# Norm between the first experts and the state-space part on ScalarE, and the transposes of the second sequence behind two convolution products

## The chip, the cores and the metric

One NeuronCore of a Trainium2 chip runs the whole kernel as one launch. The metric is the device time of that launch in microseconds. Each kernel is measured as the median of several runs. Beside it stands one profiled execution, from which all rows are taken.

## What is computed

The input is four sequences of 512 tokens with 128 channels. Four layers follow one another, each a residual step on a layer norm without weights: causal attention with relative positions, a choice among eight experts, a state-space part, and the experts again.

```python
x = x + attention(layernorm(x))
x = x + ffn(layernorm(x))          # the first experts
x = x + state_space(layernorm(x))  # the norm in question stands ahead of this
x = x + ffn(layernorm(x))          # the experts again

def layernorm(x):
    return (x - mean(x)) / sqrt(var(x) + 1e-5)

def ffn(x):                        # x itself is added to what the chosen expert gives
    chosen = argmax(x @ gate_w.T)
    return x + expert_w[chosen] @ x

def state_space(u):
    z, xBC, dt = split(u @ W_in)             # 256, 512 and 32 columns
    dt = softplus(dt + dt_bias)
    x, B, C = split(silu(causal_conv4(xBC))) # four taps along the tokens, for each channel
    y = ssd(x * dt, -exp(A_log) * dt, B, C)  # chunks of 64, decays exp(sums of A * dt)
    return norm(y * silu(z)) @ W_out
```

## The kernel before

Attention comes first, for all four sequences. Then `mix` runs the other three layers for two pairs of sequences, one pair after the other (`for g in range(G)`, with `G = 2`). A pair holds two sequences (`b` is 0 or 1), each as four tiles of 128 tokens (`NT = 4`), so eight tiles (`GT = 8`).

All engines run a program written out by hand, in order, and wait for one another on counting semaphores. No planner reorders anything: what is written behind a waiting instruction of an engine waits with it.

The stage of the change, for one pair:

- **First experts.** TensorE multiplies each tile with eight expert matrices into PSUM banks 2 to 7 (`experts`). VectorE adds them to `res` with the choice as weight, 24 instructions for a sequence in three turns of eight (`add_experts`); ScalarE and GpSimd take the remaining terms (`weigh`, `add_weighed`).
- **Norm.** VectorE takes mean and variance of each tile of `res` (`norm_stats`), ScalarE the root (`deviation`), VectorE the reciprocal and then `(res - mean) * rs` for four tiles (`norm_apply`). For the first sequence the statistics come ahead of the 24 instructions of the second sequence's experts and `norm_apply` behind them. For the second sequence both stand behind them.
- **Transposes.** TensorE turns the four normalized tiles of a sequence (`turn(1, b)`), ScalarE copies them to `xnT` (`turned_copy`). GpSimd adds the output bias to `res` once the tiles are normalized (`out_bias`).
- **Convolution.** Eight rows of 128 channels, `j` from 0 to 7, four for each sequence. For six rows (`by_vector`: 0, 1, 2, 4, 5, 6) TensorE makes one product (`conv_in`, two matmul instructions), ScalarE writes the last tap with bias and scale (`last_tap`), and VectorE adds three taps (`tap`). Rows 3 and 7 (`by_tensor`) are four-tap products on TensorE. `conv_in` for `by_tensor` waits for all gates. The first two products use banks 2 and 3, which the experts used before.
- **Step sizes.** TensorE makes raw step sizes for each sequence (`dt_raw`). VectorE adds the bias (`dt_step` 0 and 1) and takes the absolute value (step 2). ScalarE takes Exp of it. VectorE then runs a series (step 3 and on) that ends in `dt` and `dA`. The loop over `j` on VectorE has steps 0 to 2 behind row 0's taps and the series behind row 1's.
- **ScalarE's order.** `deviation(1, 0)`, `turned_copy(1, 0)`, `deviation(1, 1)`, `last_tap(0)`, `turned_copy(1, 1)`, `last_tap(1)`, Exp, the four gates Silu(z), then in a loop from `j = 2`: `last_tap(j)`, `silu(j - 2)` and the parts of the sums.
- **Sums and decays.** TensorE sums `dA` over the tokens of a chunk (`sums_turned`), ScalarE and VectorE split the sums into three bfloat16 parts (`sum_high`, `sum_rest`, `sum_middle`, `sum_low`), SyncE stores them to DRAM and loads them as rows, and TensorE's first decay product (`log_decay(0)`) waits for those rows.

Of the kernel before, what the change touches and what calls it, by code (L numbers as in the profile page):

```python
# [16 lines left out]
ALU = mybir.AluOpType  # L17
ACT = mybir.ActivationFunctionType
AX = mybir.AxisListType

P = 128
NB, N, D = 4, 512, 128
NT = N // P
# [23 lines left out]
GB = NB // G  # L47
GT = GB * NT
# [711 lines left out]
def mix(nc, sem, psum, bank, cst, ident, eps, ones, o_all, x_all, w, w_ok, cum_parts, out):  # L760
# [6 lines left out]
    LNS, FFNS, TURNED = 2, 2, 3  # L767
# [19 lines left out]
    with ExitStack() as mem:  # L787
        def tmp(name, shape, dt=fp32):
            return mem.enter_context(nc.sbuf_tensor(name, shape, dt))
# [10 lines left out]
        stats, mv = tmp("c_stats", [P, GT, 6]), tmp("c_mv", [P, GT, 2])  # L800
        sd, rs = tmp("c_sd", [P, GT]), tmp("c_rs", [P, GT])
        xn, xnT = tmp("c_xn", [P, GT, D]), tmp("c_xnT", [P, GB, N])
# [36 lines left out]
        st_ok, mv_ok, sd_ok, rs_ok, xn_ok = (sem("c_stats_done"), sem("c_mean_var"), sem("c_deviation"),  # L839
                                             sem("c_scale"), sem("c_normed"))  # L840
        t_ok, tc_ok = sem("c_turned_ok"), sem("c_turned_copied")
        sc_ok, arg_ok, base_ok, ex_ok, acc_ok = (sem("c_gate_scores"), sem("c_argmax_step"), sem("c_norm_added"),
# [57 lines left out]
        with nc.Block() as block:  # L900
# [32 lines left out]
            def _(pool):  # L933
# [10 lines left out]
                for g in range(G):  # L944
                    def base(f, b):

                        tiles = slice(b * NT, (b + 1) * NT)
                        if f == 0:
                            pool.wait_ge(x0_ok, (g * GB + b + 1) * NT)
                            pool.wait_ge(out_ok[b], g * 16 + 16)  # L950
                            mine = bass.ds(g * GT + b * NT, NT)
                            nc.gpsimd.tensor_tensor(res[:, tiles, :], x_all[:, mine, :], xn[:, tiles, :], ALU.add).then_inc(base_ok, 1)
                            return
                        pool.wait_ge(xn_ok, ((g * LNS + 1) * GB + b + 1) * NT)
                        nc.gpsimd.tensor_tensor(res[:, tiles, :], res[:, tiles, :], xn[:, tiles, :], ALU.add).then_inc(base_ok, 1)
# [13 lines left out]
                    def out_bias(b):  # L969

                        tiles = slice(b * NT, (b + 1) * NT)
                        pool.wait_ge(xn_ok, (g * LNS * GB + b + 1) * NT)
                        nc.gpsimd.tensor_tensor(res[:, tiles, :], res[:, tiles, :], w.bo[:, :].unsqueeze(1).to_broadcast([P, NT, D]),
                                                ALU.add).then_inc(ba_ok, 1)
# [45 lines left out]
            def _(dve):  # L1020
# [44 lines left out]
                for g in range(G):  # L1065
# [9 lines left out]
                    def norm_apply(k, b):  # L1075
# [4 lines left out]
                        for n in range(b * NT, (b + 1) * NT):  # L1080
                            nc.vector.tensor_scalar(xn[:, n, :], res[:, n, :], mv[:, n, 0:1], rs[:, n:n + 1],  # L1081
                                                    ALU.subtract, ALU.mult).then_inc(xn_ok, 1)

                    def argmax(f, b):

# [13 lines left out]

                    def add_experts(f, b):  # L1100
                        q = (g * FFNS + f) * GB + b
                        dve.wait_ge(arg_ok, q * 5 + 5)
                        dve.wait_ge(base_ok, q + 1)
                        for turn, (k, tiles) in enumerate(TURNS):
                            for e in range(E // 2):
# [17 lines left out]
                    norm_stats(1, 0)  # L1123
                    add_experts(0, 1)
                    norm_apply(1, 0)
                    dve.wait_ge(acc_ok, (g * FFNS * GB + 2) * TERMS_B)
                    norm_stats(1, 1)
                    norm_apply(1, 1)

# [72 lines left out]
                    for j in range(J):  # L1202
# [3 lines left out]
                        if j == 0:  # L1206
                            for i in range(DT_ABS):
                                dt_step(i)
                        if j == 1:
                            for i in range(DT_ABS, DT_STEPS):  # L1210
                                dt_step(i)
# [127 lines left out]
            def _(act):  # L1339
# [23 lines left out]
                for g in range(G):  # L1363
# [46 lines left out]
                    def last_tap(j):  # L1410
# [4 lines left out]
                                             scale=w.cw[:, r, TAPS - 1:TAPS]).then_inc(tap_ok, 1)  # L1415

                    deviation(1, 0)
                    turned_copy(1, 0)
                    deviation(1, 1)
                    last_tap(0)  # L1420
                    turned_copy(1, 1)
                    last_tap(1)
                    act.wait_ge(dts_ok, g * DT_STEPS + DT_ABS)
# [92 lines left out]
            def _(pe):  # L1516
# [25 lines left out]
                for g in range(G):  # L1542
                    def turn(k, b):
                        if k == 0:
                            pe.wait_ge(x0_ok, (g * GB + b + 1) * NT)
                        else:
                            pe.wait_ge(xn_ok, ((g * LNS + k - 1) * GB + b + 1) * NT)
                        for t in range(NT):
                            last = nc.tensor.transpose(bank[b][:, t * P:(t + 1) * P], xn[:, b * NT + t, :], ident)  # L1549
                        last.then_inc(t_ok, 1)  # L1550
# [101 lines left out]
                    pe.wait_ge(wn_ok, WN_STEPS)  # L1652
                    pe.wait_ge(tc_ok, (g * TURNED + 1) * GB + 1)
                    conv_in(0)
                    turn(1, 1)
                    dt_raw(0)
                    conv_in(1)
                    pe.wait_ge(tc_ok, (g * TURNED + 1) * GB + 2)
                    dt_raw(1)
# [184 lines left out]
```

## Time and profile before

| | us |
|---|---|
| median of 3 runs | 628.63 |
| lowest and highest run | 623.13, 629.12 |
| profiled execution | 628.88 |
| its span, first to last instruction | 627.1 |
| VectorE busy in it | 448.8 (72%) |
| TensorE busy in it | 527.9 (84%) |
| ScalarE busy in it | 342.1 (55%) |

The stage described above is passed twice in that execution, once for each pair. In the rows, times are microseconds from the span's start unless they are marked ns, L1138 is line 1138 of the kernel before, PE is TensorE, DVE VectorE and ACT ScalarE, `<-` in brackets names what ended an idle time, and a granted clock of 1.00 is 2.4 GHz, 0.50 is 1.2 GHz.

### The profile page before, as it was taken

The numbers are of one execution on the slowest core, as the hardware profiler recorded it, in microseconds if no ns is written. First come the engines' busy times: TensorE is split into PE (matmuls) and PEld (weight loads), VectorE is DVE, ScalarE is ACT, GpSimd is POOL, SyncE is SP. The second block draws the span as 40 slices with busy tenths as digits, with TensorE's granted clock in tenths as the row PEclk, the third lists the DMA queues.
The fourth block names the chain that finished last, engine by engine and source line by source line (L and its number), as shares of the span: only waits on it lengthen the run. The fifth ranks groups of instructions, "written<-read, shape, count | busy, mean of one in ns | idle before, by whom it ended". The sixth has DMA issues, their size and how long they took to land. (4 is left out here: it accounts for less than half of the span.)

```text
span 627.1 us, 20784 instructions
## 1 busy us (share of the span) xinstructions
PE 527.9 (84%) x7916; PEld 346.2 (55%) x7916; DVE 448.8 (72%) x1671; ACT 342.1 (55%) x739; POOL 194.0 (31%) x169
## 2 busy tenths in 40 slices
PE   3525999999999999999997696879969968789695
PEld 2313666666666666666664653446645435456462
DVE  6522777777677777777775458888867788889767
ACT  2522666666667666666665522777721525687323
POOL 4016232333332222333300513026812430068322
PEclk9966999999999999999999787999988989999969
DMA  7974433344444433344400800010000100100001
GB/s 205 271 221 128 102 95 93 91 114 122 122 116 109 111 90 100 87 120 122 122 5 2 247 6 0 1 33 8 3 2 1 33 1 1 25 15 4 1 2 34
DMA packets 40302, 46.50 MB, mean 74 GB/s; under 512 B 7104, under 2 KB 31936, under 8 KB 40256
## 3 DMA queue, kind: packets, MB, share of 16 engines
q1 hardware_dynamic: 40256, 45.88, 27.7%
q8 instruction: 29, 0.48, 0.3%
q14 instruction: 17, 0.14, 0.1%
HBM read 38.66 MB, written 7.21 MB: 73 GB/s over the span
## 5 line engine op out<-in xcount | busy, mean ns | idle before, releaser
L680 PE MATMUL psum<-rel,qd 128*32 128x256 f32 (+9 forms) x2048 | 126.3, 348 | 19.0 <-DMA qs<-q_parts 18.7
L518 POOL TENSOR_TENSOR qd<-qr,cst 128x512 f32<-128x512 f32 (+1 forms) x32 | 76.2, 2381 | 185.5 <-DMA qr<-q_late 164.7
L720 PE MATMUL psum<-cst,pr 128*128 128x128 f32 x640 | 98.3, 284 | 0.4 <-ACT pr L625 0.4
L634 ACT ACTIVATE pt<-psum 128x128 f32<-128x128 f32 (+3 forms) x128 | 55.7, 435 | 70.1 <-PE psum L720 67.1
L720 PEld LDWEIGHTS psum<-cst,pr 128*128 128x128 f32 x640 | 67.7, 140 | 27.9 <-issue 24.2
L583 DVE COPY pt<-psum 128x128 f32<-128x128 f32 (+3 forms) x128 | 62.4, 487 | 19.6 <-PE psum L720 18.6
L577 DVE TENSOR_REDUCE negm<-psum 128x1 f32<-128x32 f32 (+9 forms) x160 | 52.6, 340 | 32.8 <-PE psum L699 23.6
L680 PEld LDWEIGHTS psum<-rel,qd 128*32 128x32 f32 x2048 | 45.7, 111 | 49.0 <-issue 19.1
L693 PE MATMUL psum<-ks,qs 96*32 96x32 bf16 (+15 forms) x1024 | 68.8, 283 | 0.0
L625 ACT ACTIVATE pr<-pr,negm 128x352 f32<-128x352 f32 (+2 forms) x96 | 59.1, 647 | 8.6 <-DVE negm L565 8.5
L628 ACT ACTIVATE pr<-psum,negm 128x32 f32<-128x32 f32 (+9 forms) x160 | 56.0, 404 | 13.7 <-DVE negm L577 12.9
L1570 PE MATMUL psum<-ex_sb,c_xnT 128*128 128x512 f32 x128 | 60.8, 625 | 2.9 <-DVE res L1114 2.5
L1114 DVE SCALAR_TENSOR_TENSOR res<-psum,onehot,res 128x128 f32<-128x128 f32 x192 | 51.9, 342 | 11.8 <-PE psum L1570 7.1
L734 PE MATMUL psum<-pt,vh 128*32 128x128 f32 x1280 | 48.2, 276 | 6.1 <-ACT pt L634 5.3
L565 DVE CUSTOM_DVE_ANT_0 pr<-psum,rr,negl 128x288 f32<-128x288 f32 x96 | 47.9, 512 | 2.1
L1570 PEld LDWEIGHTS psum<-ex_sb,c_xnT 128*128 128x128 f32 x128 | 24.9, 203 | 33.1 <-issue 23.4
L989 POOL TENSOR_TENSOR lm<-lm,gm 128x1024 f32<-128x1024 f32 x16 | 37.7, 2357 | 16.0 <-ACT lm L1456 16.0
L641 ACT ACTIVATE rr<-psum 128x512 f32<-128x512 f32 x48 | 28.7, 597 | 22.6 <-PE psum L680 22.6
L734 PEld LDWEIGHTS psum<-pt,vh 128*32 128x32 f32 x1280 | 32.3, 109 | 14.1 <-DVE pt L583 13.7
L693 PEld LDWEIGHTS psum<-ks,qs 96*32 96x32 bf16 x1024 | 30.6, 99 | 16.1 <-issue 0.2
L1381 ACT ACTIVATE weighed<-psum,onehot 128x128 f32<-128x128 f32 x64 | 17.4, 382 | 28.5 <-PE psum L1570 15.9
L699 PE MATMUL psum<-mneg,msel 128*32 128x32 bf16 x640 | 32.2, 181 | 0.0
(189 smaller groups left out, 886.0 us busy)
## 6 DMA issues: line engine op xcount, KB each, us to landing
qr<-q_late SPq DMA_DIRECT2D x16, 768.0 KB, 6.7
rel<-in_relx SPq DMA_DIRECT2D x16, 272.0 KB, 6.8
qr<-q_late SPq DMA_DIRECT2D x16, 256.0 KB, 4.1
q_parts<-qpt SPq DMA_DIRECT2D x12, 256.0 KB, 4.7
qs<-q_parts SPq DMA_DIRECT2D x16, 192.0 KB
cum_l<-in_head_sel SPq DMA_DIRECT2D x8, 384.0 KB, 7.4
qs<-q_parts SPq DMA_DIRECT2D x16, 128.0 KB
k_parts<-kpt SPq DMA_DIRECT2D x12, 128.0 KB, 5.0
```

The lines of the kernel that those rows point to most:

```text
L518: nc.gpsimd.tensor_tensor(qd[i][:, blocks, :].rearrange("p k (b a) -> p b k a", a=QB), qr[i][:, :, :].rearrange("p b (k a) -> p b k a", a= ...
L577: nc.vector.tensor_reduce(negm[:, m % STEPS:m % STEPS + 1], s_bank[m % S_BANKS][:, 0:(n + 1) * TQ], AX.X, ALU.max, negate=True).then_inc(m ...
L583: nc.vector.tensor_copy(pt[t][:, :, r, :], t_bank[m % T_BANKS][:, 0:(t + 1) * P].rearrange("p (j m) -> p j m", m=P)).then_inc(ev[0], 1)
L625: nc.scalar.activation(pr[n][:, 0:(n + 1) * TQ], pr[n][:, 0:(n + 1) * TQ], ACT.Exp, bias=negm[:, m % STEPS:m % STEPS + 1], scale=-1.0).the ...
L628: nc.scalar.activation(pr[n][:, 0:(n + 1) * TQ], s_bank[m % S_BANKS][:, 0:(n + 1) * TQ], ACT.Exp, bias=negm[:, m % STEPS:m % STEPS + 1]).t ...
L634: nc.scalar.activation(pt[t][:, :, r, :], t_bank[m % T_BANKS][:, 0:(t + 1) * P].rearrange("p (j m) -> p j m", m=P), ACT.Copy).then_inc(ev[ ...
L680: last = nc.tensor.matmul(to[row:row + 32, 0:hi - lo], qd[i][:, first // QB, 32 * c:32 * c + 32], rel[i][:, N - first + lo:N - first + hi] ...
L693: last = nc.tensor.matmul(s[row:row + 32, 0:w], qs[i][:, c, 2 * first:2 * first + 2 * QB], ks[i][:, c, 0:w], start=n >= WIDE, stop=n >= WI ...
L720: last = nc.tensor.transpose(t_bank[m % T_BANKS][:, j * P:(j + 1) * P], pr[n][:, j * P:(j + 1) * P], ident)
L734: last = nc.tensor.matmul(o_bank[VW * b:VW * b + VW, t * P:(t + 1) * P], vh[i][:, b * NT + j, :], keys[:, :, place(b), :], start=(j == 0), ...
L1114: nc.vector.scalar_tensor_tensor(out=res[:, n, :], in0=bank[2 + u % EX_BANKS][:, e * D:(e + 1) * D], scalar=onehot[:, n, k * E // 2 + e:k ...
L1570: nc.tensor.matmul(bank[2 + u % EX_BANKS], tile(n), w.ex[:, 4 * k:4 * k + 4, :].rearrange("p e d -> p (e d)"), start=True, stop=True).then ...
```

## The change

Five things change, in `mix` alone:

- The norm ahead of the state-space part is applied by ScalarE (`norm_apply` on ScalarE, activation Identity with `scale = rs` and `bias = off`). VectorE makes `rs` and `off = -mean * rs` (`norm_scale`). The norm ahead of the last experts stays on VectorE.
- For the first sequence `norm_scale` stands between the first and the second turn of the second sequence's 24 expert instructions, and ScalarE's activations come ahead of `turned_copy(1, 0)`.
- TensorE's first convolution product waits for the second turn of those expert instructions (it reuses their bank) in place of the norm. The transposes of the second sequence move behind `conv_in(0)`, `dt_raw(0)` and `conv_in(1)`.
- On ScalarE `norm_apply(1)` stands between `last_tap(0)` and `last_tap(1)`, and `turned_copy(1, 1)` behind `last_tap(1)`.
- On VectorE step 0 of the step sizes stays behind row 0's taps, steps 1 and 2 stand behind row 1's, and the series behind row 2's.

```diff
-                        pool.wait_ge(xn_ok, (g * LNS * GB + b + 1) * NT)
+                        pool.wait_ge(xs_ok, (g * GB + b + 1) * NT)
                         nc.gpsimd.tensor_tensor(res[:, tiles, :], res[:, tiles, :], w.bo[:, :].unsqueeze(1).to_broadcast([P, NT, D]),
...
+                    def norm_scale(b):
+                        e = g * LNS * GB + b
+                        dve.wait_ge(sd_ok, e + 1)
+                        nc.vector.reciprocal(rs[:, b * NT:(b + 1) * NT], sd[:, b * NT:(b + 1) * NT]).then_inc(rs_ok, 1)
+                        dve.wait_ge(rs_ok, e + 1)
+                        nc.vector.scalar_tensor_tensor(out=off[:, b * NT:(b + 1) * NT], in0=mv[:, b * NT:(b + 1) * NT, 0], scalar=-1.0,
+                                                       in1=rs[:, b * NT:(b + 1) * NT], op0=ALU.mult, op1=ALU.mult).then_inc(sh_ok, 1)
...
                     norm_stats(1, 0)
-                    add_experts(0, 1)
-                    norm_apply(1, 0)
+                    add_experts(0, 1, (0,))
+                    norm_scale(0)
+                    add_experts(0, 1, (1, 2))
                     dve.wait_ge(acc_ok, (g * FFNS * GB + 2) * TERMS_B)
                     norm_stats(1, 1)
-                    norm_apply(1, 1)
+                    norm_scale(1)
...
                         if j == 0:
-                            for i in range(DT_ABS):
+                            dt_step(0)
+                        if j == 1:
+                            for i in range(1, DT_ABS):
                                 dt_step(i)
-                        if j == 1:
+                        if j == 2:
                             for i in range(DT_ABS, DT_STEPS):
                                 dt_step(i)
...
+                    def norm_apply(b):
+                        act.wait_ge(sh_ok, g * GB + b + 1)
+                        for n in range(b * NT, (b + 1) * NT):
+                            nc.scalar.activation(xn[:, n, :], res[:, n, :], ACT.Identity, bias=off[:, n:n + 1], scale=rs[:, n:n + 1]).then_inc(xs_ok, 1)
+
                     deviation(1, 0)
+                    norm_apply(0)
                     turned_copy(1, 0)
                     deviation(1, 1)
                     last_tap(0)
+                    norm_apply(1)
+                    last_tap(1)
                     turned_copy(1, 1)
-                    last_tap(1)
...
                     turn(1, 0)
                     pe.wait_ge(wn_ok, WN_STEPS)
                     pe.wait_ge(tc_ok, (g * TURNED + 1) * GB + 1)
+                    pe.wait_ge(acc_ok, g * FFNS * GB * TERMS_B + unit_read(3 * NT + 1)[1])
                     conv_in(0)
-                    turn(1, 1)
                     dt_raw(0)
                     conv_in(1)
+                    turn(1, 1)
                     pe.wait_ge(tc_ok, (g * TURNED + 1) * GB + 2)
                     dt_raw(1)
```

## Rows read from the trace of the kernel before

**Rows 1.** Chain of waits, 505 to 560 us: start, length, what

```profile
515.84 0.60 ACT c_xnT L1371
...
525.19 0.30 DVE xd L1172
...
531.77 0.44 DVE dA L1188
...
532.25 1.07 PE psum L1610 x8
...
536.38 0.69 DVE cum_k L1148
...
547.74 1.02 PE psum L1696 x4
```

**Rows 2.** Timeline of VectorE, same stretch: start, length, line, operation [idle before, releaser]

```profile
507.04 6.36 DVE L1114 SCALAR_TENSOR_TENSOR res<-psum,onehot,res 128x128 f32<-128x128 f32 x24
...
513.52 1.11 DVE L1081 TENSOR_SCALAR c_xn<-res,c_mv,c_rs 128x128 f32<-128x128 f32 x4
...
515.55 0.28 DVE L1073 BATCH_NORM_AGGREGATE c_mv<-c_stats 128x2 f32<-128x6 f32 x3
...
519.48 2.32 DVE L1138 SCALAR_TENSOR_TENSOR xbc<-psum,cw_sb,xbc 128x511 f32<-128x511 f32 x3 [1.50 <-ACT xbc L1414]
...
522.63 0.42 DVE L1169 SCALAR_TENSOR_TENSOR xd<-xd 128x256 f32<-128x256 f32 x1
...
532.11 2.31 DVE L1138 SCALAR_TENSOR_TENSOR xbc<-psum,cw_sb,xbc 128x511 f32<-128x511 f32 x3
```

**Rows 3.** Timeline of ScalarE, same stretch

```profile
516.34 0.29 ACT L1367 ACTIVATE c_sd<-c_mv,eps 128x4 f32<-128x4 f32 x1
...
522.29 1.28 ACT L1424 ACT_TABLE_LOAD   x1
523.58 0.42 ACT L1424 ACTIVATE xd<-xd 128x256 f32<-128x256 f32 x1
...
527.99 0.78 ACT L1414 ACTIVATE xbc<-psum,cb_sb,cw_sb 128x512 f32<-128x512 f32 x1 [0.26 <-PE psum L1596]
...
534.41 0.77 ACT L1414 ACTIVATE xbc<-psum,cb_sb,cw_sb 128x512 f32<-128x512 f32 x1
```

**Rows 4.** Timeline of TensorE, same stretch

```profile
514.69 1.11 PE L1549 MATMUL psum<-cst,c_xn 128*128 128x128 f32 x4 [3.75 <-DVE c_xn L1081]
516.58 2.05 PE L1596 MATMUL psum<-c_xnT,win_sb 128*128 128x512 f32 x2 [0.78 <-ACT c_xnT L1371]
...
521.29 0.97 PE L1602 MATMUL psum<-win_sb,c_xnT 128*128 128x32 f32 x8
522.10 2.84 PE L1625 MATMUL psum<-win_sb,c_xnT 128*128 128x256 f32 x12
...
527.79 3.68 PE L1589 MATMUL psum<-c_xnT,taps_sb 128*128 128x512 f32 x8
...
540.47 1.12 PE L1596 MATMUL psum<-c_xnT,win_sb 128*128 128x512 f32 x2 [1.51 <-DVE xbc L1138]
```

**Rows 5.** Chain of waits, 300 to 627 us, pieces of other places

```profile
357.51 1.65 ACT c_xn L1355 x4
...
402.18 1.07 PE psum L1610 x8
...
459.21 2.06 PE psum L1795 x16
...
470.67 3.61 PE psum L1795 x16
```

**Rows 6.** Line L1042, whole span: duration ns min/median/max, starts, forms

```profile
L1042 DVE SCALAR_TENSOR_TENSOR first_offset<-first_mv,first_rs x6: 161/162/665, 354.3 to 616.3; 128x4 f32<-128x4 f32 x6
```

**Rows 7.** Stretches: length, busy us of PE, PEld, DVE, ACT, POOL, granted clock, DMA

```profile
512.90:514.70 1.80, 0.01 (x1) 0.01 (x1) 1.76 (x8) 0.00 (x0) 0.00 (x0) 0.52 0.00 0
...
518.60:519.50 0.90, 0.90 (x7) 0.90 (x6) 0.02 (x1) 0.78 (x1) 0.73 (x1) 0.50 0.00 0
```

More of the change, by code:

```diff
@@ L800, in mix @@
         stats, mv = tmp("c_stats", [P, GT, 6]), tmp("c_mv", [P, GT, 2])
-        sd, rs = tmp("c_sd", [P, GT]), tmp("c_rs", [P, GT])
+        sd, rs, off = tmp("c_sd", [P, GT]), tmp("c_rs", [P, GT]), tmp("c_offset", [P, GT])
         xn, xnT = tmp("c_xn", [P, GT, D]), tmp("c_xnT", [P, GB, N])
@@ L840, in mix @@
                                              sem("c_scale"), sem("c_normed"))
+        sh_ok, xs_ok = sem("c_shift"), sem("c_normed_by_scalar")
         t_ok, tc_ok = sem("c_turned_ok"), sem("c_turned_copied")
@@ L953, in base @@
                             return
-                        pool.wait_ge(xn_ok, ((g * LNS + 1) * GB + b + 1) * NT)
+                        pool.wait_ge(xn_ok, (g * GB + b + 1) * NT)
                         nc.gpsimd.tensor_tensor(res[:, tiles, :], res[:, tiles, :], xn[:, tiles, :], ALU.add).then_inc(base_ok, 1)
@@ L1098, in argmax, with add_experts @@
                         nc.vector.tensor_tensor(onehot[:, mine, :], key[:, mine, :], best[:, mine].unsqueeze(2).to_broadcast([P, NT, E]), ALU.is_equal).then_inc(arg_ok, 1)
-                    def add_experts(f, b):
+                    def add_experts(f, b, turns=(0, 1, 2)):
                         q = (g * FFNS + f) * GB + b
@@ L1103, in add_experts @@
                         dve.wait_ge(base_ok, q + 1)
-                        for turn, (k, tiles) in enumerate(TURNS):
+                        for turn in turns:
+                            k, tiles = TURNS[turn]
                             for e in range(E // 2):
@@ L1546, in turn @@
                         else:
-                            pe.wait_ge(xn_ok, ((g * LNS + k - 1) * GB + b + 1) * NT)
+                            pe.wait_ge(xs_ok if k == 1 else xn_ok, (g * GB + b + 1) * NT)
                         for t in range(NT):
```

## The prediction

> **What bounds the kernel now.** I read four views, in this order, and I follow the second pair of sequences throughout. The first pair does the same work 130.1 us earlier (its cumulative sums start at 402.18, those of the second at 532.25) [rows 1, 5], so what one pair loses or gains counts twice.
>
> First the chain of waits over the stretch after the first experts [rows 1]. The reader is to see that this stretch is serial. The copy of the transposed tokens ends at 516.44, the long row of small VectorE steps that make the step sizes starts at 525.19 and ends with `dA` at 532.21, TensorE starts on `dA` 0.04 later, the low part of the sums is ready at 537.07, and the first decay product waits for its rows from DRAM until 547.74. From `dA` to that product there are 15.5 us without a gap that VectorE or ScalarE could give back.
>
> Second, VectorE's timeline [rows 2]: which of its work is the path. It adds 24 expert terms in 6.36 us, normalizes four tiles in 1.11, takes the second sequence's statistics until 515.83, and then stands idle for 1.50 before the first convolution row at 519.48 (three taps, 2.32). The absolute value that ends the first three step-size instructions is ready at 522.63 + 0.42 = 523.05. Here is the point that matters later: between 525.19 and 532.21 VectorE runs the step-size series without waiting, and the third convolution row (`tap(2)`, 532.11, 2.31) comes behind it.
>
> Third, ScalarE's timeline [rows 3]: its order is fixed, and `last_tap(2)`, on which `tap(2)` waits, stands far back in it. Behind a table load (1.28), Exp at 523.58, another table load and four gates, it runs at 527.99 and ends at 528.77, that is 5.2 us after Exp has begun. Today that costs nothing, because VectorE is busy with the series until 532.2.
>
> Fourth, TensorE's timeline and its granted clock [rows 4, 7]. After 3.75 us without work the engine is at 0.50 (1.2 GHz), and it still is at 518.60 to 519.50. The convolution product of two matmuls takes 2.05 there, and 1.12 at full clock; it ran in 1.12 at 540.47 although TensorE had been idle for 1.51 before it.
>
> **The change part by part.** Four things change per pair.
>
> (a) VectorE loses the eight normalizing instructions (two times 1.11 us) [rows 2] and gets two offset instructions (162 ns each in the only like row [rows 6]). ScalarE gets eight activations with scale and offset; four such took 1.65 us [rows 5]. The reciprocal and the offset of the first sequence go between the first eight and the last sixteen expert terms, about 0.2 us each with their start; its activations, transposes and copy then lie beside those sixteen terms (about 4.2 of the 6.36 us), which is their cover. Without it their 1.65 + 1.13 + 0.60 us would stand on the path. The transposes are four matmuls, 1.11 to 1.13 at the low clock [rows 4].
>
> The Trainium skill, "ScalarE: Activation LUTs", section "Rules for kernel authors", advises against this part: it gives additions and multiplications to VectorE and not to ScalarE. The trace agrees on the price, 1.65 against 1.11; by the rule alone the sum is rival C, and by the rows the price is covered.
>
> (b) The first convolution product no longer waits for VectorE's normalizing. Expert terms: 513.4 as now plus 0.4 for the two inserted instructions, 513.8. Statistics of the second sequence: from 513.52 + 1.11 = 514.63 to 515.83 they took 1.2, so until 515.0. Deviation 0.29 [rows 3], until 515.3. `last_tap(0)` is queued behind that deviation; it takes 0.78 (the row of `last_tap(2)`), until 516.1. Its product is ready by then at either clock: the first copy is done near 513.1, and 513.1 + 2.05 = 515.15. So the first row of taps starts at 516.1 where it started at 519.48: a gain of 3.4 us.
>
> (c) The second sequence's normalizing, transposes and copy stand behind two convolution products. Offset at 515.7, activations from 516.1 to 517.75, then `last_tap(1)` until 518.5; transposes until 518.9, copy until 519.5, step-size products (0.97) until 520.5. VectorE: taps 516.1 + 2.3 = 518.4, one step-size instruction (at most 0.3, like the one at 525.19 on twice the columns), second row of taps from 518.7 to 521.0, then 0.3 + 0.42 until 521.75. Both new waits, `last_tap(1)` behind the activations and the products behind the copy, are ready 0.2 and 0.5 us before VectorE asks. Exp therefore starts at 521.75 where it started at 523.58: of 3.4 us gained 1.8 are left. GpSimd's output bias now waits for ScalarE's activations; it has nothing else to do until the decays, which come far behind.
>
> (d) The step-size series is moved behind `tap(2)`. This is the term that decides. `tap(2)` waits for `last_tap(2)`, and that still stands behind Exp, a table load and four gates: 521.75 + 5.2 = 526.95. VectorE has nothing else in its queue after 521.75, so it stands idle for 5.2 us. Then three taps, 2.3, until 529.25, and the series, 532.21 - 525.19 = 7.0, until 536.25. `dA` was ready at 532.2, so it is 4.0 us later. Queued behind it are everything VectorE still has in this stage and the sums on TensorE, for which the DMAs of the decay rows wait.
>
> What goes with `tap(2)` comes out from behind `dA`, and I looked whether that returns its 2.3 us. It does not: the middle part of the sums starts on ScalarE behind `last_tap(4)`, which began at 534.41, 2.2 us behind `dA`, and that one waits for a product on TensorE, not for `tap(2)`. So the rest of the stage moves as a block.
>
> (e) A consequence that no line of the change names: TensorE's idle time. Its four-tap product (3.68 us, begun at 527.79 when the last gate was done) now ends near 529.7, and the sums wait for `dA` until 536.25: 6.6 us without work. 3.75 us were enough for the half clock [rows 4, 7], so I take the sums at 1.2 GHz. Sixteen 128 x 128 products of one line took 2.06 at one place and 3.61 at another [rows 5], 1.55 more, so the eight of the sums lose about 0.8. The convolution product behind them loses 2.05 - 1.12 = 0.9. `last_tap(4)` waits for both, so the middle part starts 1.7 us later. The bounds are 0, if the clock holds, and this 1.7.
>
> The Trainium skill, "TensorE: Matmul & The Clock Gate", Part 1, says that the throttled clock is the default, which activity releases. By it the products behind the pause are slow and the sum is 640.3; with a clock that holds it is 636.9. The trace's granted clock agrees with the rule.
>
> **The sum.** Per pair 4.0 + 1.7 = 5.7, for two pairs 11.4. The profiled execution took 628.88 us (its span is 627.1, with 1.8 around it), 0.25 above the median of 628.63. 628.9 + 11.4 = 640.3, call it **640**.
>
> **Rivals.**
>
> A, the forecast: `dA` late and the sums at half clock, 640.
>
> B: `dA` late, clock holds. For: a pause of 1.51 us did no harm. Against: the pause is four times as long. Two times 4.0: 636.9.
>
> C: the lateness of `dA` is hidden, and only the dearer normalizing is left, four groups at 1.65 - 1.11 = 0.54: 628.9 + 2.2 = 631. For: VectorE has 2.3 us less behind `dA`. Against: the block behind `dA` is ordered by ScalarE and DMA [rows 1].
>
> D, the other side: the earlier start carries through to the end. Its place is VectorE's wait ahead of `tap(2)`. Exp is 1.8 us earlier, and if the whole stage followed it, two times 1.8 would be gained: 625.2. The point from which it decides: `last_tap(2)` must be done by 532.2 - 7.0 - 2.3 = 522.9 for `dA` to be no later than now. Exp alone ends at about 522.2, and one table load takes 1.28. For it speaks only that VectorE has less work; against it is ScalarE's order.
>
> E: TensorE is at the low clock during the gate products too. Twelve of sixteen took 2.84 at full clock [rows 4]; at half they end near 526.8 and the last four near 528.7, the convolution product near 530.7, and `last_tap(2)` near 531.5, 4.5 later than above: 640.3 + 9 = 649. Against: TensorE's pauses ahead of them are now under 2 us.
>
> **How the numbers follow.** A 0.57, B 0.18, C 0.10, D 0.07, E 0.08. The likeliest is A, so 640. The range has to hold A and B, with about half a per cent of spread below B, and reaches above A to the half of the way to E, as a part of the gates may be slow: 633 to 646, with 0.76 to 0.8 of the chance. One per cent, about what a measurement of this kernel can tell from no change, is 6.3 us: 622.3 to 634.9. Faster by over 1%: part of D, 0.05. Slower by over 1%: A, E and most of B, 0.78. Within 1%: C and what is left of B and D, 0.17.
>
> **What would show it.** Right: in the profile after, VectorE's idle time ahead of the third row of taps is about 5 us and released by ScalarE's `xbc`; the first row of taps starts about 3.4 us sooner after the expert terms; `dA` ends about 22.5 us behind the end of the expert terms, where it was 18.8; TensorE's sums have over 6 us idle ahead of them and a granted clock of 0.5. Wrong: no idle time ahead of `tap(2)` (then D or C), sums at clock 1.0 (B), gate products of twice the length (E), or a first decay product that starts at the same distance from the expert terms as now (C).

## The result and the profile after

The kernel after takes 643.18 us (641.81 to 643.67) where the one before took 628.59 beside it (623.13 to 629.12): a ratio of 1.023 with an interval of 1.0189 to 1.0271, so slower; whether by more than 2%, the interval leaves open. The forecast was 640, 11.4 us above the profiled execution; 14.6 us between the medians came. The profiled execution took 643.67, its span is 641.9 against 627.1.

The table measures each pair from the start of the second sequence's expert terms on VectorE (t0), so that what lies ahead of the stage drops out. "Low part" is the end of the first low part of the sums on VectorE, "first decay" the start of the first decay product. A cell has the first and the second pair, in us.

| stretch | before | after | longer by |
|---|---|---|---|
| t0 to the first row of taps | 12.44, 12.44 | 9.00, 9.00 | -3.44, -3.44 |
| t0 to Exp | 16.87, 16.54 | 15.04, 14.43 | -1.83, -2.11 |
| t0 to the end of `dA` | 25.48, 25.16 | 30.36, 29.13 | 4.88, 3.97 |
| end of `dA` to the low part | 4.87, 4.87 | 6.67, 6.67 | 1.80, 1.80 |
| low part to the first decay | 10.71, 10.68 | 11.47, 11.47 | 0.76, 0.79 |
| t0 to the first decay | 41.06, 40.70 | 48.50, 47.27 | 7.44, 6.57 |

The last line holds 14.0 of the 14.8 us by which the span grew. The other 0.8 lies ahead of the first pair's t0 (0.5) and behind the second pair's first decay product (0.25). So the loss is in this stage, twice.

The chain of waits of the kernel after, for the same stretch as [rows 1] (start, length, engine, what, line):

```profile
523.98 1.55 ACT c_xn L1433 x4
...
528.06 5.15 PE psum L1645 x16
...
534.11 0.79 ACT xbc L1427
534.92 0.76 DVE xbc L1149
...
537.47 1.76 DVE xd L1185
...
543.72 0.44 DVE dA L1199
544.20 1.92 PE psum L1630 x8
...
555.47 4.99 PE psum L1609 x8
...
560.94 1.30 DVE xd L1165 x2
562.28 1.04 PE psum L1717 x4
```

Before, the step-size series ran on VectorE from 525.19 to `dA` without waiting [rows 1, 2]. Now the chain goes through sixteen gate products (5.15), a convolution product, `last_tap(2)` (534.11) and the row of taps (534.92) before the long part of the series can begin at 537.47. Behind `dA` the sums take 1.92 where they took 1.07, and ahead of the first decay product the chain now has a four-tap product of 4.99 at 555.47, where [rows 1] end with a wait for DRAM.

VectorE's timeline after (start, length, line, operation, in brackets the idle time before it and its releaser), to be held against [rows 2]; the first line belongs to the first pair:

```profile
398.32 2.32 DVE L1149 SCALAR_TENSOR_TENSOR xbc<-psum,cw_sb,xbc 128x511 f32<-128x511 f32 x3 [6.13 <-ACT xbc L1427]
...
515.01 2.13 DVE L1124 SCALAR_TENSOR_TENSOR res<-psum,onehot,res 128x128 f32<-128x128 f32 x8
...
517.44 4.22 DVE L1124 SCALAR_TENSOR_TENSOR res<-psum,onehot,res 128x128 f32<-128x128 f32 x16
...
524.01 2.32 DVE L1149 SCALAR_TENSOR_TENSOR xbc<-psum,cw_sb,xbc 128x511 f32<-128x511 f32 x3 [0.29 <-ACT xbc L1427]
...
534.92 2.31 DVE L1149 SCALAR_TENSOR_TENSOR xbc<-psum,cw_sb,xbc 128x511 f32<-128x511 f32 x3 [5.51 <-ACT xbc L1427]
...
543.72 0.43 DVE L1199 TENSOR_TENSOR dA<-dt,a_sb 128x256 f32<-128x256 f32 x1
```

The first row of taps comes 2.35 us behind the expert terms (524.01 against 517.44 + 4.22), where it was 6.08. Ahead of `tap(2)` VectorE stands idle for 5.51 us, 6.13 in the first pair.

ScalarE's timeline after, against [rows 3]:

```profile
529.44 0.42 ACT L1444 ACTIVATE xd<-xd 128x256 f32<-128x256 f32 x1 [1.28 <-DVE xd L1180]
529.88 1.28 ACT L1412 ACT_TABLE_LOAD   x1
...
534.11 0.78 ACT L1427 ACTIVATE xbc<-psum,cb_sb,cw_sb 128x512 f32<-128x512 f32 x1 [0.26 <-PE psum L1616]
```

Exp, a table load, the gates, and only then `last_tap(2)`, 5.45 us from the start of Exp to its end. That is the wait of VectorE above.

TensorE's timeline after, against [rows 4]; the first two lines belong to the first pair:

```profile
387.74 1.06 PE L1569 MATMUL psum<-cst,c_xn 128*128 128x128 f32 x4 [2.14 <-ACT c_xn L1433]
389.49 1.92 PE L1622 MATMUL psum<-win_sb,c_xnT 128*128 128x32 f32 x8 [0.69 <-ACT c_xnT L1384]
...
525.57 0.66 PE L1569 MATMUL psum<-cst,c_xn 128*128 128x128 f32 x4 [2.13 <-ACT c_xn L1433]
526.91 1.15 PE L1622 MATMUL psum<-win_sb,c_xnT 128*128 128x32 f32 x8 [0.69 <-ACT c_xnT L1384]
...
544.20 1.92 PE L1630 MATMUL psum<-cst,dA 128*32 128x128 f32 x8 [6.61 <-DVE dA L1199]
546.04 2.08 PE L1616 MATMUL psum<-c_xnT,win_sb 128*128 128x512 f32 x2
...
554.22 1.25 PE L1616 MATMUL psum<-c_xnT,win_sb 128*128 128x512 f32 x2 [2.19 <-DVE xbc L1149]
555.27 5.20 PE L1609 MATMUL psum<-c_xnT,taps_sb 128*128 128x512 f32 x8
```

And the stretches with the granted clock (columns as in [rows 7]; the clock is the third number from the right):

```profile
388.90:391.40 2.50, 1.91 (x9) 1.91 (x10) 1.95 (x3) 1.82 (x2) 0.14 (x1) 0.50 0.00 0
...
524.50:525.60 1.10, 0.03 (x1) 0.03 (x1) 1.03 (x3) 1.10 (x4) 0.01 (x1) 1.00 0.00 0
...
544.20:546.10 1.90, 1.90 (x9) 1.30 (x9) 0.00 (x0) 0.00 (x0) 0.00 (x0) 0.50 0.00 0
...
555.40:558.00 2.60, 2.60 (x5) 1.05 (x4) 2.49 (x5) 1.30 (x2) 0.00 (x0) 0.50 0.13 31
```

TensorE falls to 0.50 (1.2 GHz) at three places: behind the pause of 6.61 ahead of the sums, in the four-tap product behind a pause of 2.19 (5.20 us where the first one of the stage takes 3.68 [rows 4]), and, in the first pair alone, behind the pause of 2.14 ahead of the second sequence's transposes. In the second pair nearly the same pause, 2.13, left it at 1.00.

### The profile page after: what moved, and what is told of

Its sections match the earlier page's. It is cut to its first block and busy times, and to the rows that moved or that the text cites. A ratio compares the mean times of both kernels' runs of the same rounds, so it can differ in the third digit from the quotient of the medians.

```text
span 641.9 us, 20790 instructions
## 1 busy us (share of the span) xinstructions
PE 535.0 (83%) x7916; PEld 348.1 (54%) x7916; DVE 445.4 (69%) x1659; ACT 348.6 (54%) x755; POOL 194.3 (30%) x169
## 5 line engine op out<-in xcount | busy, mean ns | idle before, releaser
L628 ACT ACTIVATE pr<-psum,negm 128x32 f32<-128x32 f32 (+9 forms) x160 | 56.0, 404 | 14.8 <-DVE negm L577 14.0
L641 ACT ACTIVATE rr<-psum 128x512 f32<-128x512 f32 x48 | 28.7, 597 | 22.6 <-PE psum L680 22.6
L1149 DVE SCALAR_TENSOR_TENSOR xbc<-psum,cw_sb,xbc 128x511 f32<-128x511 f32 (+2 forms) x36 | 26.7, 746 | 13.1 <-ACT xbc L1427 12.2
```

The costliest lines, as they stand in the source:

```text
L628: nc.scalar.activation(pr[n][:, 0:(n + 1) * TQ], s_bank[m % S_BANKS][:, 0:(n + 1) * TQ], ACT.Exp, bias=negm[:, m % STEPS:m % STEPS + 1]).t ...
```

## The experiments

The theory: the series behind `tap(2)` makes the whole loss, through ScalarE's order and through TensorE's clock. The rivals: the dearer normalizing on ScalarE costs, or the moved transposes do, or something that no line of the change names.

**One part undone: the series ahead of `tap(2)` again.**

```diff
                         if j == 1:
-                            for i in range(1, DT_ABS):
-                                dt_step(i)
-                        if j == 2:
-                            for i in range(DT_ABS, DT_STEPS):
+                            for i in range(1, DT_STEPS):
                                 dt_step(i)
```

> The changed kernel with one part undone: the step-size series stands behind the second row of taps again, as before the change; everything else of the change stays. Theory 1 (the place of the series decides): VectorE goes on with the series as soon as Exp is done. Exp starts 14.4 us behind the start of the second sequence's expert terms in the changed kernel (16.5 before), so dA is ready about 21.9 behind it, where it was 25.2 before the change and 29.15 after it. TensorE's sums then queue behind its four-tap product for about 0.5. Gain against the kernel before about 3 us per pair: 622 to 624. No idle time of 5 us ahead of the third row of taps, and a granted clock of 1.0 in the sums. Theory 2 (the normalizing on ScalarE is what costs, or the new order of the transposes): the series does not matter, and the kernel stays above 635. Theory 3 (any reordering of VectorE's queue here is hidden, the DMA chain decides): 628 to 629.

Measured: 628.13 us, ratio to the kernel before 1.0002 (0.9972 to 1.0033). The whole loss goes away with this one part. The first theory's 622 to 624 did not come, though: the gain that the earlier start should have left doesn't show in the time. VectorE's timeline of this kernel, then TensorE's:

```profile
505.83 2.13 DVE L1124 SCALAR_TENSOR_TENSOR res<-psum,onehot,res 128x128 f32<-128x128 f32 x8
...
528.03 0.43 DVE L1199 TENSOR_TENSOR dA<-dt,a_sb 128x256 f32<-128x256 f32 x1
```

```profile
525.70 3.68 PE L1606 MATMUL psum<-c_xnT,taps_sb 128*128 128x512 f32 x8
529.31 1.06 PE L1627 MATMUL psum<-cst,dA 128*32 128x128 f32 x8
...
545.43 1.02 PE L1714 MATMUL psum<-cum_l,cum_s 96*128 96x512 bf16 x4 [2.04 <-DMA cum_l<-cum_parts]
546.96 1.12 PE L1664 MATMUL psum<-xbc 128*64 128x64 f32 x16
```

`dA` ends 22.0 and 22.6 us behind t0, 3.5 and 2.5 earlier than before. Three things take that back. The sums start 0.54 and 0.86 behind `dA` (0.06 before), as they are now queued behind the four-tap product that ends at 529.38. From the low part to the first decay product it is 11.28 and 11.31 where it was 10.7, released by DMA. And the pause of 2.04 ahead of that product leaves TensorE at a lower clock behind it; the same stretch of this kernel and of the kernel before:

```profile
545.40:549.00 3.60, 3.56 (x29) 2.75 (x30) 0.87 (x2) 3.20 (x6) 1.00 (x2) 0.67 0.07 23
```

```profile
547.70:551.00 3.30, 3.26 (x32) 2.21 (x32) 1.65 (x4) 3.29 (x6) 0.94 (x2) 1.00 0.07 16
```

The first pair's decay product to the second pair's t0 takes 90.20 instead of 89.33, and from the second pair's to the end of the span it is 80.3 instead of 79.3. So about 1 us more per pair is given back behind the stage.

**One part alone: only the series moved, in the kernel before.**

```diff
-                        if j == 1:
+                        if j == 2:
                             for i in range(DT_ABS, DT_STEPS):
                                 dt_step(i)
```

> The kernel before with one part of the change alone: the step-size series stands behind the third row of taps. Theory 1: the third row waits for ScalarE until 528.8 of the old time line, then 2.3 and 7.0, so dA is ready near 538.1 instead of 532.2, 5.9 later; TensorE's sums stand behind a pause of over 6 us and run at the half clock, and the rest of the stage loses about 2.6 as it did in the changed kernel. 8.5 per pair, 645 to 646. Theory 2 (the other parts cost the time): under 635.

Measured: 647.07 us, ratio 1.0318 (1.0256 to 1.038); the profiled execution, at 643.49, is the lowest of four. TensorE's timeline of this kernel:

```profile
545.23 1.92 PE L1610 MATMUL psum<-cst,dA 128*32 128x128 f32 x8 [6.61 <-DVE dA L1188]
...
562.37 1.02 PE L1696 MATMUL psum<-cum_l,cum_s 96*128 96x512 bf16 x4 [1.26 <-DMA cum_l<-cum_parts]
```

The same pause of 6.61 and the same slow sums as after the whole change, with `dA` 30.57 and 31.22 behind t0. The series alone makes the whole loss. Whether the other parts give some of it back is not shown, as this interval overlaps that of the whole change. From the low part to the first decay it is 10.80 and 10.51 here, as before: the loss between those two points does not come with the series.

**The normalizing alone, with the old order of transposes and series.**

```diff
-                    last_tap(1)
                     turned_copy(1, 1)
+                    last_tap(1)
...
                     conv_in(0)
+                    turn(1, 1)
                     dt_raw(0)
                     conv_in(1)
-                    turn(1, 1)
```

The step-size loops stand as in the kernel before too.

> The changed kernel with only the norm's move kept: ScalarE applies the norm, VectorE makes scale and offset between the expert terms, but the transposes of the second sequence stand between the first convolution product and the first step-size products again, ScalarE copies them ahead of its second last tap, and VectorE's step-size instructions are in the old order. Theory 1: the first row of taps starts 3.4 us earlier as in the changed kernel, but the first convolution product's lead is lost behind the second sequence's transposes, so the step sizes of the second sequence come last: Exp about 1 us earlier than before, dA 0.3 to 1 earlier per pair: 626.5 to 628.5. Theory 2 (the norm on ScalarE is what costs): above 631.

Measured: 635.12 us, ratio 1.0094 (1.0061 to 1.0126). TensorE's timeline of this kernel, then VectorE's:

```profile
522.02 1.12 PE L1567 MATMUL psum<-cst,c_xn 128*128 128x128 f32 x4 [3.89 <-ACT c_xn L1431]
522.93 1.75 PE L1620 MATMUL psum<-win_sb,c_xnT 128*128 128x32 f32 x8
```

```profile
524.72 0.29 DVE L1177 TENSOR_TENSOR xd<-psum,dtb_sb 128x128 f32<-128x128 f32 x1 [1.94 <-PE psum L1620]
...
528.13 0.29 DVE L1177 TENSOR_TENSOR xd<-psum,dtb_sb 128x128 f32<-128x128 f32 x1 [3.12 <-PE psum L1620]
```

Neither theory holds as it stood: the time is above the second one's 631, and yet the taps start 9.0 us behind t0, as the first one said. But with the transposes ahead TensorE waits 3.89 for ScalarE's normalized tiles, works on at half clock, and VectorE waits 1.94 and 3.12 for the step-size products. Exp is 0.6 and 0.9 later than before, `dA` 1.1 and 1.4. So the transposes' place behind two convolution products, with the orders on ScalarE and VectorE that go with it, is what turns the early taps into an early Exp.

**`last_tap(2)` and its product ahead of Exp and the gates.** The series stays behind `tap(2)`; only the place in ScalarE's order changes.

```diff
                     turned_copy(1, 1)
+                    last_tap(2)
                     act.wait_ge(dts_ok, g * DT_STEPS + DT_ABS)
...
                     for j in range(2, J):
-                        if j in by_vector:
+                        if j > 2 and j in by_vector:
                             last_tap(j)
```

On TensorE `conv_in(2)` goes ahead of the gate products accordingly.

> The changed kernel with the series left behind the third row of taps, but ScalarE's last tap of that row and TensorE's product for it stand ahead of Exp and the gates. Theory 1 (it is the place of that tap in ScalarE's queue that makes VectorE wait): the third row of taps starts within 1 us of the end of the first three step-size instructions, dA is ready about 24 us behind the start of the expert terms (25.2 before, 29.15 in the changed kernel), the pause ahead of the sums falls under 2 us and the half clock with it: 626 to 628. Theory 2 (the series is delayed by something else than that wait, as the amount of work ahead of it): above 637.

Measured: 633.26 us (627.56 to 636.26), ratio 1.0087 (1.0056 to 1.0119), where 626 to 628 were expected; the profiled execution, at 629.28, lies at the low end. VectorE's timeline of it:

```profile
522.30 2.32 DVE L1149 SCALAR_TENSOR_TENSOR xbc<-psum,cw_sb,xbc 128x511 f32<-128x511 f32 x3 [1.12 <-ACT xbc L1427]
...
531.10 0.43 DVE L1199 TENSOR_TENSOR dA<-dt,a_sb 128x256 f32<-128x256 f32 x1
```

The wait ahead of `tap(2)` is 1.71 and 1.12, and `dA` ends 25.35 and 24.75 behind t0, no later than before. So the wait is made by the place of `last_tap(2)` in ScalarE's queue and not by the series' new place as such. From t0 to the first decay it is 0.4 us longer than before in each pair, with 11.3 to 11.5 behind the low part. In the second pair the second four-tap product took 4.82 behind a pause of 1.87, and VectorE's `xd` came last ahead of the first decay product, as in the kernel after. What else keeps the median 5.6 us above the kernel before, this trace does not show.

**The pause ahead of the sums filled.** Seven products whose result nobody reads, behind the four-tap product on TensorE; the rest is the kernel after.

```diff
+                    def fill(n):
+                        for _ in range(n):
+                            nc.tensor.matmul(bank[1], w.win[:, DI:DI + P], xnT[:, 0, :], start=True, stop=True)
...
                         if j == 3:
+                            fill(7)
                             pe.wait_ge(dts_ok, g * DT_STEPS + DT_STEPS)
```

> The changed kernel with work for TensorE in its pause ahead of the sums: seven convolution products (two matmuls each) into a free bank whose result nobody reads, behind the four-tap product and ahead of the wait for dA. dA is not moved. If the half clock after the pause costs what the prediction says (1.7 to 1.8 us per pair ahead of the middle part of the sums), the eight matmuls of the sums take 1.06 instead of 1.92, the product behind them 1.1 instead of 2.02, and the kernel is 3 to 4 us faster than the changed one: 639 to 640. If the clock lies off the path or does not answer to such work, 643. If the products themselves are in the way of the sums: above 644.

Measured: 639.89 us, ratio 1.0179 (1.011 to 1.0248). TensorE's timeline:

```profile
543.12 1.06 PE L1634 MATMUL psum<-cst,dA 128*32 128x128 f32 x8 [0.60 <-DVE dA L1199]
...
552.30 3.59 PE L1609 MATMUL psum<-c_xnT,taps_sb 128*128 128x512 f32 x8
...
559.24 1.02 PE L1722 MATMUL psum<-cum_l,cum_s 96*128 96x512 bf16 x4 [2.05 <-DMA cum_l<-cum_parts]
```

With `dA` as late as ever (30.0 in both pairs) the sums take 1.06 and the product 1.12 again, and from `dA` to the low part it is 4.87, as before the change. That settles the 1.8 us per pair between `dA` and the low part: they are the clock behind the pause. The second four-tap product is at 3.59 too, and yet the first decay product comes 11.47 and 11.31 behind the low part, now released by DMA with 2.05 of idle time.

**A second fill,** `fill(1)` ahead of the last convolution row (`j == 6`), on top of the first.

> As the last, and one more such product ahead of the last convolution row, where the changed kernel's TensorE pauses for 2.2 us and its second four-tap product then takes 5.2 instead of 3.6. If that second fall of the clock is the loss that the prediction did not have, the second four-tap product takes 3.6 again and the kernel is 1 to 2 us faster than the last one: 638. If DMA of the decay rows ends the stage all the same: as the last one, within 0.5.

Measured: 638.22 us, ratio 1.0158 (1.009 to 1.0226), not to be told from the run above. It decides nothing, since the four-tap product that it was to speed up was already at 3.59 there. Low part to first decay: 11.31 and 11.70.

So something else makes those 0.7 us, in every kernel with the new normalizing and not in the one with the series alone. All of these kernels have a new tile of 32 bytes per partition, `c_offset`, which shifts every tile behind it. The runs that follow look at addresses. `cum_k`, which the stores of the sums read, begins at byte 113920 of its partition before, a multiple of 256, and at 113952 after; the tiles that the decay rows are loaded into (`cum_s`, `cum_l`) move by 32 bytes as well.

**A tile of 32 bytes that nothing uses, in the kernel before.**

```diff
         sd, rs = tmp("c_sd", [P, GT]), tmp("c_rs", [P, GT])
+        unused = tmp("c_unused", [P, GT])
```

> The kernel before with an unused tile of 32 bytes per partition at the place where the change puts its offset tile; all tiles behind it, those of the decay rows among them, lie 32 bytes higher, as in the changed kernel, and no instruction differs. Theory 1 (addresses): all kernels with the offset tile took 11.3 to 11.5 us from the low part of the sums to the first decay product where those without it took 10.5 to 10.8; here it is 11.3 to 11.5 too, TensorE's idle time ahead of that product is about 2.0 instead of 1.4, and some of the products behind it run at the half clock: 630 to 632. Theory 2 (the longer way comes from the change's order of work): 10.7, and 628.

Measured: 632.20 us against 628.63, ratio 1.0055 (1.0023 to 1.0087). TensorE's timeline, then the DMAs in the chain of waits between the low part and the first decay product, in the kernel before and in this one:

```profile
548.75 1.02 PE L1697 MATMUL psum<-cum_l,cum_s 96*128 96x512 bf16 x4 [2.07 <-DMA cum_l<-cum_parts]
```

```profile
537.09 1.67 DMA cum_parts<-cum_k
...
545.13 2.48 DMA cum_l<-cum_parts
```

```profile
537.44 1.68 DMA cum_parts<-cum_k
...
545.49 3.12 DMA cum_l<-cum_parts
```

Low part to first decay: 11.42 and 11.34, with not one instruction changed. The chain shows where. The store of the first sequence's sums lands as fast as before, and SyncE issues the loads as fast; the longer piece is the last load, 3.12 from issue to landing instead of 2.48. Beside that load the store of the second sequence's sums is in flight, issued 0.1 us behind it, and it lands later too, in 2.6 to 2.7 us where it took 1.9 to 2.0.

These are 1.4 us in the two pairs together. The other half of the first theory did not come: behind the pauses of 2.15 and 2.07 ahead of the decay products the granted clock is 1.00. Where the rest of the 3.6 lies, this trace, at 629.84 near the low end, does not show.

**The series back, and the new tile at 64 bytes.** The first experiment with `tmp("c_offset", [P, 2 * GT])`.

> The changed kernel with the series back behind the second row of taps, as in the first experiment, and the offset tile made 64 bytes instead of 32, so that the tiles behind it lie 64 bytes higher than before the change. The first experiment gained 3.6 us in the two stages but gave 1.9 back behind them, where products ran at the half clock after an idle time of 2.0. Theory 1 (addresses): 10.7 from the low part to the first decay product, 0.6 less per pair than there, and no half clock behind it: 622 to 624. Theory 2: as the first experiment, 627 to 628.

Measured: 626.63 us, ratio 0.9967 (0.9933 to 1.0001). `dA` at 22.62 and 22.63, low part to first decay 11.31 and 11.16. The first theory's 10.7 and 622 to 624 did not come: 64 bytes do not help.

**The kernel after, with the tile at 64 bytes.**

> The changed kernel with nothing but its offset tile made 64 bytes instead of 32. If the addresses are part of what the prediction missed, it is faster by up to the 0.6 us per pair that the DMA takes: 641.5 to 642.5. But in the changed kernel the first decay product was released by VectorE behind a four-tap product at the half clock and not by DMA, so it may as well stay within 0.5 of the changed kernel, 643.

Measured: 642.03 us, ratio 1.0207 (1.0152 to 1.0262). `dA` at 29.15 and low part to first decay 11.47 in both pairs: 64 bytes change nothing here either. `cum_k` is then at a multiple of 64, not of 256.

**The series back, 64 bytes, and one unread product ahead of the second transposes,** so that TensorE's pause there is shorter:

```diff
                     conv_in(1)
+                    nc.tensor.matmul(bank[1], w.win[:, DI:DI + P], xnT[:, 0, :], start=True, stop=True)
                     turn(1, 1)
```

> The second of these kernels with one convolution product more on TensorE, into a free bank whose result nobody reads, ahead of the second sequence's transposes, where TensorE is idle for 2.1 us in the changed kernel and the clock fell in one pair and not in the other. If that matters, Exp starts 14.4 us behind the start of the expert terms in both pairs (it was 15.0 to 15.1 where the clock had fallen) and the kernel gains 0.5 to 1 us on the second: 621 to 623. If the product is in the way of the transposes: no gain or a loss of up to 1.

Measured: 626.04 us, ratio 0.9951 (0.992 to 0.9983). Exp is at 14.43 in both pairs and `dA` at 21.95 and 21.96; without the product Exp stood at 15.1 and `dA` at 22.6 in both pairs of the run with the series back and 64 bytes, and in the second pair of the first experiment. The pause ahead of the transposes is 1.27 and 1.28 with it. The 621 to 623 that were expected did not come, and the interval overlaps that of the run without the product.

**The same with the tile at 256 bytes,** `tmp("c_offset", [P, 8 * GT])`.

> As the last of the four kernels before (series back behind the second row of taps, one unread product ahead of the second sequence's transposes), with the offset tile made 256 bytes instead of 64. The shift of 64 bytes had left 11.2 to 11.5 us from the low part of the sums to the first decay product. The decay tiles of the kernel before start at a multiple of 256 bytes, and here they do again. If the DMAs answer to that: 10.5 to 10.8 as in the kernel before, 0.6 to 0.7 less per pair: 623.5 to 625. If it is the mere shift or something else of the change: 11.2 to 11.5 and 626.

Measured: 624.31 us against 628.52, ratio 0.9915 (0.9882 to 0.9949), which beats both kernels. VectorE's timeline and TensorE's:

```profile
506.18 2.13 DVE L1124 SCALAR_TENSOR_TENSOR res<-psum,onehot,res 128x128 f32<-128x128 f32 x8
...
527.71 0.42 DVE L1199 TENSOR_TENSOR dA<-dt,a_sb 128x256 f32<-128x256 f32 x1
```

```profile
544.01 1.02 PE L1715 MATMUL psum<-cum_l,cum_s 96*128 96x512 bf16 x4 [1.24 <-DMA cum_l<-cum_parts]
545.40 0.69 PE L1664 MATMUL psum<-xbc 128*64 128x64 f32 x16
```

Low part to first decay 10.55 and 10.51, the pause ahead of the decay products 1.29 and 1.24 where the first experiment had 2.02 and 2.04, and the products behind it at 0.69 instead of 1.12. From t0 to the first decay: 37.86 and 37.83, 3.2 and 2.9 less than before.

**An unused tile of 256 bytes, in the kernel before.**

> The kernel before with the unused tile made 256 bytes instead of 32. If the start at a multiple of 256 bytes is what counts: 10.5 to 10.8 us from the low part of the sums to the first decay product and no loss, 628 to 629, where the unused tile of 32 bytes gave 632. If any shift of the tiles costs: 11.3 and 631 to 632.

Measured: 628.87 us against 628.52, ratio 1.001 (0.9982 to 1.0038). Its TensorE timeline:

```profile
547.44 1.02 PE L1697 MATMUL psum<-cum_l,cum_s 96*128 96x512 bf16 x4 [1.32 <-DMA cum_l<-cum_parts]
```

10.50 and 10.58 behind the low part: of the shifts tried (32, 64 and 256 bytes) the one that keeps to multiples of 256 leaves the way short and costs nothing.

## Why the prediction was right or wrong

The time fell inside the range and the mechanism of the likeliest case came, but two steps missed, both on the low side: a pause of TensorE taken as under 2 us, and a tail taken as moving as a block. The upper end of the range is not what its own words give, as half of the way from A to E is 644.7 and not 646; the measured 643.18 lies below both.

**Step (a), the normalizing covered: held.** Four activations took 1.64, of which 1.55 lie on the chain. The advice cited from the Trainium skill, "ScalarE: Activation LUTs", section "Rules for kernel authors", against additions and multiplications on ScalarE agrees with the price, as 1.64 is more than VectorE's 1.11 [rows 2]. The kernel of 624.31 us keeps that normalizing and is faster than the one before. With the old order of transposes and series, where TensorE waits for the second sequence's normalizing, the kernel was 0.9% slower; in the kernel before, an unused tile of the size of the new one cost 0.55%.

**Step (b), 3.4 us: 3.44 in both pairs.** The prediction's reading of VectorE ahead of the first row of taps leaves out the second sequence's normalizing, 1.11 from 516.87; no term of the sum rests on that.

**Step (c), Exp 1.8 us earlier: 1.83 and 2.11.** What else stood there of TensorE, "pauses ahead of them are now under 2 us" (under rival E), failed: the pause ahead of the second transposes was 2.14 and 2.13. In the first pair the clock fell in it, transposes and step-size products took 1.06 and 1.92 instead of 0.66 and 1.15, and `tap(2)` came later (21.14 behind t0 against 19.91). That is rival E in small, and it makes 0.9 of the 14.0 us: `dA` is 4.88 later there in place of the forecast 4.0.

**Step (d), `dA` 4.0 later: 3.97 in the second pair.** VectorE's idle time was 5.51 against the 5.2 forecast. The kernel with the series put back has no such loss, and the one with `last_tap(2)` put ahead has a wait of 1.1 to 1.7 in its place. So the forecast's cause is shown: the wait is ScalarE's order.

**The last sentence of (d), "the rest of the stage moves as a block", failed.** From the low part to the first decay it is 0.76 and 0.79 longer, 1.55 us that were forecast at nothing. Two causes lie over one another there. The pause of 2.19 ahead of the last convolution row, 1.51 before [rows 4], is followed by a four-tap product of 5.20 instead of 3.59, which makes `xd` late. And the DMAs behind the decay rows take some 0.7 longer with the tiles at their new addresses. The second alone is enough to give 11.3 to 11.5: the run with the pause ahead of the sums filled has the fast four-tap product and still 11.31 to 11.47, the unused tile 11.34 to 11.42. That the slow four-tap product alone would be enough as well is not shown; it is only read from the kernel after, where VectorE's `xd` and not the DMA came last; a kernel after the change with addresses at a multiple of 256 was not run.

**Step (e), 1.7 per pair: 1.80 in both.** The pause was 6.61 for a forecast of 6.6, the clock 0.50, sums and product 0.86 and 0.96 longer than before. Filling the pause gives all of it back. This agrees with the Trainium skill, "TensorE: Matmul & The Clock Gate", Part 1, by which the throttled clock is the default and activity releases it.

**The sum.** `dA` 8.85 for 8.0, clock behind `dA` 3.60 for 3.4, the tail 1.55 for 0: 14.0 for 11.4.

**The rivals.** B, a clock that holds, fell with the sums at 0.50. C, hidden lateness, fell with the first decay product 7 us further from t0. D, the other side, did not come, but its condition was the right one: with `last_tap(2)` put ahead of Exp `dA` is no later than before. That kernel is not faster than the one before, though. The earlier start carries through, 3.2 and 2.9 us per pair, with the series back ahead of `tap(2)`, addresses at 256 and a shorter pause. How it is shared among those three, the runs at 628.13, 626.63, 626.04 and 624.31 tell only roughly, as most of their intervals overlap.

## What to carry to other kernels

Before work is put behind a wait in one engine's fixed order, look up where the instruction that ends the wait stands in the other engine's order, and what is ahead of it there. Where that lengthens a pause of TensorE, price every product behind it, and behind each later pause that grows, at half clock, rather than moving the rest of the stage as a block. And when a change adds a tile, look where the tiles behind it come to lie: DMAs that read and write them can take longer from there, some 0.7 us per pair here, and what shows it is the wait for their landing, not an instruction.

## What the runs showed of the hardware that was not expected

**Addresses.** A tile of 32 bytes that nothing uses made the kernel before 0.55% slower (0.23 to 0.87), one of 256 bytes did nothing (0.1%, -0.18 to 0.38). From the low part of the sums to the first decay product it is 10.5 to 10.8 us in all kernels whose `cum_k` starts at a multiple of 256 bytes, and 11.2 to 11.7 in all others, 64 bytes among them. A store of `cum_k` with no other DMA of the stage beside it does not pay (1.67 and 1.68); the last load and the second store, in flight together, do (2.48 and 3.12 for the load). The Trainium skill, "DMA: Bandwidth & Descriptors", section "How a descriptor splits into AXI transactions", says that a transaction has to start at a 256-byte boundary, and that a descriptor which doesn't start on one fetches bytes that it doesn't use. The runs agree in the boundary; that the splitting is the cause, and whether the loads pay for their own addresses or for the store beside them, no run here shows.

**The clock behind short pauses.** After pauses of about 2.1 us the granted clock came out both ways: it fell behind 2.14 in the first pair and stayed at 1.00 behind 2.13 in the second, at the same place of the same execution. In all kernels that have a pause of 2.13 to 2.15 there, it fell in seven pairs and held in seven; behind 1.26 to 1.28, with the unread product, it held in all four. Ahead of the decay products it was 0.67 over the next 3.6 us behind 2.04 in the first experiment, and 1.00 behind 2.07 with the unused tile of 32 bytes. So the length of the pause alone does not decide it. One kernel can have either outcome in either pair, 0.6 to 1 us each time, and part of the spread between executions may come from there.
